# A fused block of retention and feed-forward on one core: the opening written out in a changed order, and filler matmuls in TensorE's waits

**Profile.** How to read it: one execution, slowest core, us unless ns; L and a number is a source line. 1 busy time by engine, 2 the same in 40 slices (tenths; PEclk the granted TensorE clock), 3 DMA queues, 4 the chain that set the end, 5 groups by cost and what they waited for, 6 DMA issues and landing times.

```text
span 757.7 us, 29146 instructions
## 1 busy us (share of the span) xinstructions
PE 730.6 (96%) x12093; PEld 643.4 (85%) x12093; DVE 605.7 (80%) x1273; ACT 462.8 (61%) x889; POOL 583.2 (77%) x641
## 2 busy tenths in 40 slices
PE   4699999999999999999999999999999999999986
PEld 3577888898889889888888988888898898889875
DVE  6788688978978787997879789797878978786555
ACT  4166556656665666656566666756666575656664
POOL 3668788887888887797778888888878987777651
PEclk9899999999999999999999999999999999999999
DMA  9422121211212221221212222222222212122101
GB/s 327 128 59 58 38 43 39 49 31 38 57 30 71 44 60 43 51 61 33 69 40 47 62 51 45 44 72 44 45 50 58 51 40 55 34 41 55 33 15 29
DMA packets 66402, 42.46 MB, mean 56 GB/s; under 512 B 38232, under 2 KB 55904, under 8 KB 66272
## 3 DMA queue, kind: packets, MB, share of 16 engines
q1 hardware_dynamic: 65552, 39.81, 22.6%
q10 hardware_dynamic: 720, 0.80, 0.3%
HBM read 11.22 MB, written 4.20 MB: 20 GB/s over the span
## 4 chain that ended last, share of the span: by engine, by line
PE 88%; POOL 3%; DVE 3%; ACT 2%; DMA 2%; issue 1%; SPq 1%; ACTq 0%; POOLq 0%; DVEq 0%
PE ring L310 51%; PE outs L310 14%; PE O_E L310 13%; PE ring L325 7%; PE O_O L310 2%; PE ring L349 2%; DMA consts<-in_const 1%; DMA v<-v_odd 1%; POOL gn_rstd L1185 1%; POOL qT L1169 0%; DVE swapped L912 0%; ACT y L678 0%; POOL rot_k L1175 0%; ACT normed L626 0%; DVE turned L907 0%
## 5 line engine op out<-in xcount | busy, mean ns | idle before, releaser
L1192 POOL TENSOR_TENSOR y<-y,gate 128x512 f32<-128x512 f32 x123 | 161.4, 1329 | 39.4 <-ACT y L678 39.4
L310 PEld LDWEIGHTS outs<-wo_gated,y 128*128 128x128 f32 x992 | 119.7, 192 | 6.5 <-POOL y L1192 1.9
L1175 POOL TENSOR_TENSOR rot_k<-rot_k,sin_k 128x256 f32<-128x256 f32 x128 | 99.4, 798 | 30.6 <-DVE sin_k L929 29.6
L310 PE MATMUL outs<-wo_gated,y 128*128 128x128 f32 x992 | 121.9, 276 | 1.1 <-POOL y L1192 1.0
L1185 POOL TENSOR_TENSOR gn_rstd<-gn_var,minus_half 128x8 f32<-128x8 f32 x64 | 105.3, 1645 | 5.0
L1169 POOL TENSOR_TENSOR qT<-qT,swapped 128x512 f32<-128x512 f32 x64 | 82.8, 1294 | 30.9 <-DVE swapped L912 30.7
L956 DVE TENSOR_REDUCE gn_sum<-N 128x4 f32<-128x512 f32 x118 | 75.3, 679 | 37.6 <-ACT N L666 37.6
L678 ACT ACTIVATE y<-ring,gn 128x512 f32<-128x512 f32 x126 | 90.8, 776 | 5.1 <-PE ring L325 5.1
L936 DVE TENSOR_TENSOR A<-ring,consts 128x256 f32<-128x256 f32 x128 | 48.1, 417 | 57.3 <-PE ring L310 57.2
L639 ACT ACTIVATE v_odd<-ring 128x512 f32<-128x512 f32 x64 | 38.3, 599 | 88.0 <-PE ring L310 88.0
L648 ACT ACTIVATE kT<-ring 128x512 f32<-128x512 f32 x64 | 38.2, 597 | 82.0 <-PE ring L325 82.0
(11 more groups left out here) (167 smaller groups left out, 2076.3 us busy)
## 6 DMA issues: line engine op xcount, KB each, us to landing
v<-v_odd SPq DMA_DIRECT2D x128, 128.0 KB, 2.3
k_odd<-rot_k SPq DMA_DIRECT2D x128, 64.0 KB, 2.2
X<-in_x SPq DMA_DIRECT2D x16, 256.0 KB, 3.0
out<-X SPq DMA_DIRECT2D x15, 256.0 KB, 2.6
key_tables<-in_const SPq DMA_DIRECT2D x7, 256.0 KB, 8.4
rotary_q<-in_const_q SPq DMA_DIRECT2D x2, 512.0 KB, 8.3
gates<-stored_rows SPq DMA_DIRECT2D x8, 128.0 KB, 3.2
N<-in_w_qkT SPq DMA_DIRECT2D x1, 512.0 KB, 4.6
```

What stands on the lines that cost most here:

```text
L310: return e.matmul(o, lhsT, rhs, start=start, stop=stop, skip_group_check=True)
L1175: done = e.tensor_tensor(turned[:, n, :, :], turned[:, n, :, :], sin[:, n, :, :], op)
L1192: e.tensor_tensor(y[:, n % NY, :], y[:, n % NY, :], gate[:, n % 2, :], ALU.mult).then_inc(sem["y"])
```

**Timings so far.**

| what | us |
|---|---|
| median of 3 runs | 760.28 (758.09 to 762.66) |
| the profiled execution, its own time | 759.5 |
| its span in the trace | 757.7 |

**Reference program.**

```python
mod = (_silu(L0_c) @ L0_wmod).reshape(L0_c.shape[0], 6, 1, -1)
sa, ca, ga, sb, cb, gb = (mod[:, 0], ..., mod[:, 5])
ga = (2 * (ga >= 0) - 1) * jnp.maximum(jnp.abs(ga), 0.25)      # gb the same
h = _layernorm(x, axis=-1) * (1 + ca) + sa
x = x + ga * attention(h)
h = _layernorm(x, axis=-1) * (1 + cb) + sb
x = x + gb * ffn(h)

def attention(x):
    q, k, v, g = x @ Wq.T, x @ Wk.T, x @ Wv.T, x @ Wg.T         # q, k rotated by position
    scores = (q @ k.T) * D ** (-0.5) * decay                    # causal, decay gamma_h ** (t - s)
    o = scores @ v
    o = (o - mean(o)) * rsqrt(var(o) + EPS) * gn_weight + gn_bias
    return (o * _silu(g)) @ Wo.T

def ffn(x):                                                     # x_prev: x one token earlier
    r = sigmoid((mu_r * x + (1 - mu_r) * x_prev) @ W_r.T)
    k = square(relu((mu_k * x + (1 - mu_k) * x_prev) @ W_k.T))
    return r * (k @ W_v.T)
```

**Modification.**

- The operations of the first steps are written out one by one on every engine; the loops over `steps` begin each operation where the written-out part left it.
- SyncE issues `swap_v(0)` before `swap_k(0)`, and `store_gates` after `swap_v(2)` instead of before it.
- GpSimd splits the gate weights (`split_w_g`, low part) after the statistics of the third norm instead of between `rotate_k(0)` and `rotate_q(3)`, and does `gate_weights(0, 0)` after `rotate_q(7)` instead of before it.
- ScalarE applies the third norm (`norm_apply(2, 0)`) after `copy_kT(3)` instead of before it.
- `mod_gates` writes `out_bank` instead of taking a ring bank; `attend` of chunks 1 and 3 waits until the rows are read.
- `keep_busy` issues filler matmuls whose results nobody reads: 12 narrow ones (float32, 128 columns) before the first query projection, 15 wide ones (float32r, 512 columns) before `project_v(0, 0)`, 7 wide ones before `scores(0)`, and 5 and 4 wide ones before the two last transposes.

```diff
             def mod_gates():
-                bank = take_bank("mod_gates", ("gate_clips", 3))
+                bank = bank_of["mod_gates"] = out_bank
...
+            def keep_busy(bank, n, wide):
+
+                data = wqk["hi"][:, 0:W] if wide else ident
+                for _ in range(n):
+                    matmul(bank[:, 0:W if wide else P], data[:, 0:P], data, True, True)
...
                 if i in SPARE:
+                    at.wait_ge("gate_clips", 3)
                     hold_heads(i)
...
             mod_columns()
+            transpose_n(0, 0)
+            keep_busy(out_bank, 12, False)
+            project_q(0)
+            project_q(1)
+            project_q(2)
+            project_k(0)
+            project_q(3)
+            project_v(0, 1)
+            keep_busy(out_bank, 15, True)
+            project_v(0, 0)
+            project_k(1)
+            transpose_n(1, 0)
+            transpose_k(0)
+            keep_busy(out_bank, 7, True)
+            scores(0)
+            state(0)
+            project_q(4)
+            project_v(1, 1)
+            mod_gates()
+            project_v(1, 0)
+            project_k(2)
+            transpose_k(1)
+            attend(0)
+            scores(1)
+            recall(0)
+            state(1)
...
+            at.wait_ge("n_O", NCHUNK)
+            keep_busy(O[1][:, :, :].rearrange("p n v -> p (n v)"), 5, True)
             last_transpose(0)
+            keep_busy(O[1][:, :, :].rearrange("p n v -> p (n v)"), 4, True)
             last_transpose(1)
...
+            copy_kT(3)
+            norm_apply(2, 0)
...
             norm_rstd(0, 0)
+            norm_rstd(1, 0)
+            rotate_q(0)
+            rotate_q(1)
+            rotate_q(2)
+            rotate_k(0)
+            rotate_q(3)
+            low_h(1)
+            rotate_k(1)
+            norm_rstd(2, 0)
+            split_w_g()
+            rotate_q(4)
...
+            rotate_q(7)
+            gate_weights(0, 0)
...
+            swap_v(0)
+            swap_k(0)
+            swap_k(1)
+            swap_v(1)
+            swap_k(2)
+            swap_v(2)
+            store_gates()
+            swap_k(3)
+            swap_v(3)
+            load_gates(0)
```

More of the change, by code:

```diff
@@ L541, in _ @@
             mod_columns()
+            transpose_n(0, 0)
[24 more added lines that the diff above has]
+            state(1)
+            project_q(5)
+            project_v(2, 1)
+            project_v(2, 0)
+            project_k(3)
+            transpose_k(2)
+            attend(1)
+            scores(2)
+            recall(1)
+            state(2)
+            project_q(6)
+            project_v(3, 1)
+            project_v(3, 0)
+            project_k(4)
+            free_heads(1)
+            transpose_k(3)
+            attend(2)
+            scores(3)
+            recall(2)
+            state(3)
+            project_q(7)
+            project_v(4, 1)
+            project_v(4, 0)
+            project_k(5)
+            transpose_n(2, 0)
+            transpose_k(4)
+            attend(3)
+            scores(4)
+            recall(3)
+            state(4)
+            project_q(8)
+            project_v(5, 1)
+            project_gate(0)
+            project_v(5, 0)
+            project_gate(1)
+            project_k(6)
+            free_heads(3)
             for step in steps:
@@ L546, in _ @@
                     turn_heads(i)
-                for i in due(step, 1, NCHUNK):
+                for i in due(step, 1, NCHUNK, 5):
                     transpose_k(i)
-                for i in due(step - 1, 1, NCHUNK):
+                for i in due(step - 1, 1, NCHUNK, 4):
                     attend(i)
-                for i in due(step, 1, NCHUNK):
+                for i in due(step, 1, NCHUNK, 5):
                     scores(i)
-                for i in due(step - 1, 1, NCHUNK):
+                for i in due(step - 1, 1, NCHUNK, 4):
                     recall(i)
-                for i in due(step, 1, NCHUNK):
+                for i in due(step, 1, NCHUNK, 5):
                     state(i)
@@ L560, in _ @@
                     project_ffn_out(g)
-                for m in due(step + 4, 1, NCHUNK):
+                for m in due(step + 4, 1, NCHUNK, 9):
                     project_q(m)
-                for i in due(step + 1, 1, NCHUNK):
+                for i in due(step + 1, 1, NCHUNK, 6):
                     project_v(i, 1)
-                for i in due(step - 4, 1, NCHUNK):
+                for i in due(step - 4, 1, NCHUNK, 1):
                     project_gate(2 * i)
-                for _ in due(step, 1, 1):
-                    mod_gates()
-                for i in due(step + 1, 1, NCHUNK):
+                for i in due(step + 1, 1, NCHUNK, 6):
                     project_v(i, 0)
@@ L572, in _ @@
                     transpose_n(g, 1)
-                for i in due(step - 4, 1, NCHUNK):
+                for i in due(step - 4, 1, NCHUNK, 1):
                     project_gate(2 * i + 1)
-                for i in due(step + 2, 1, NCHUNK):
+                for i in due(step + 2, 1, NCHUNK, 7):
                     project_k(i)
-                for g in due(step + 5, GC, NGROUP):
+                for g in due(step + 5, GC, NGROUP, 3):
                     transpose_n(g, 0)
@@ L584, in _ @@
                     project_ffn_k(LAST - 1)
[L585 to L588, removed]
             project_r(LAST - 1)
@@ L765, in _ @@
             round_h(0)
+            split_w_g()
+            split_w_v()
+            norm_apply(1, 0)
+            copy_v(0, 1)
+            copy_v(0, 0)
+            round_h(1)
+            copy_kT(0)
+            copy_v(1, 1)
+            copy_v(1, 0)
+            round_w_k()
+            copy_kT(1)
+            square(0, 0)
+            square(0, 1)
+            copy_v(2, 1)
+            copy_v(2, 0)
+            copy_kT(2)
+            scale_norm()
+            square(1, 0)
+            square(1, 1)
+            copy_v(3, 1)
+            copy_v(3, 0)
+            copy_kT(3)
+            norm_apply(2, 0)
+            square(2, 0)
+            square(2, 1)
+            copy_v(4, 1)
+            copy_v(4, 0)
+            round_h(2)
+            copy_kT(4)
+            square(3, 0)
+            square(3, 1)
+            copy_v(5, 1)
+            gate_silu(0)
+            copy_v(5, 0)
+            gate_silu(1)
+            copy_kT(5)
+            scale_head(0)
+            scale_head(1)
             for step in steps:
-                for _ in due(step + 14, 1, 1):
-                    split_w_g()
-                for i in due(step, 1, NCHUNK):
+                for i in due(step, 1, NCHUNK, 4):
                     square(i, 0)
-                for i in due(step, 1, NCHUNK):
+                for i in due(step, 1, NCHUNK, 4):
                     square(i, 1)
@@ L774, in _ @@
                     act_r(g)
-                for i in due(step + 2, 1, NCHUNK):
+                for i in due(step + 2, 1, NCHUNK, 6):
                     copy_v(i, 1)
-                for _ in due(step + 6, 1, 1):
-                    split_w_v()
-                for i in due(step - 3, 1, NCHUNK):
+                for i in due(step - 3, 1, NCHUNK, 1):
                     gate_silu(2 * i)
-                for i in due(step + 2, 1, NCHUNK):
+                for i in due(step + 2, 1, NCHUNK, 6):
                     copy_v(i, 0)
@@ L788, in _ @@
                     act_k(g)
-                for g in due(step + 6, GC, NGROUP, 1):
+                for g in due(step + 6, GC, NGROUP, 3):
                     round_h(g)
-                for _ in due(step + 1, 1, 1):
-                    round_w_k()
-                for g in due(step + 7, GC, NGROUP, 1):
+                for g in due(step + 7, GC, NGROUP, 3):
                     norm_apply(g, 0)
@@ L796, in _ @@
                     norm_apply(g, 1)
-                for i in due(step + 2, 1, NCHUNK):
+                for i in due(step + 2, 1, NCHUNK, 6):
                     copy_kT(i)
-                for i in due(step - 3, 1, NCHUNK - 1):
+                for i in due(step - 3, 1, NCHUNK - 1, 1):
                     scale_head(2 * i)
-                for i in due(step - 3, 1, NCHUNK - 1):
+                for i in due(step - 3, 1, NCHUNK - 1, 1):
                     scale_head(2 * i + 1)
-                for _ in due(step, 1, 1):
-                    scale_norm()
                 for g in due(step - 9, GC, LAST):
@@ L1071, in _ @@
             centre_w_v()
+            norm_stats(1, 0)
+            rotate_q(0)
+            split_w("w_v", raw_vc, wv)
+            rotate_q(1)
+            rotate_q(2)
+            rotate_k(0)
+            rotate_q(3)
+            full_h(1)
+            rotate_k(1)
+            norm_stats(2, 0)
+            mask(0, 1)
+            mask(0, 0)
+            add_state(0)
+            mod_gates()
+            rotate_q(4)
+            rotate_k(2)
+            mask(1, 1)
+            mask(1, 0)
+            add_state(1)
+            rotate_q(5)
+            norm_heads(0, 0)
```

(111 more changed lines are left out.)

**Predicted.** TensorE was taken to bound the steady part; opening and later terms summed to 5.2 us, less 0.5 for VectorE, so 760.3 less 4.7 gave 755.6 us, range 752.0 to 759.4.

**Effect.** The kernel needs nearly the same time, 0.34% less.

The changed kernel takes 756.88 us in the median of 20 executions, against 759.63 for 20 of the kernel before, 2.75 us less; the ratio is 0.9966 with a 95% interval of 0.9956 to 0.9977. The forecast was 4.7 us less.

What follows compares the result with a forecast made beforehand.

Steps and rivals of the forecast that it cites:

- a lead from the opening arrives whole: Steady part: TensorE is busy 200.00 of 200 us, so what the opening or tail saves should reach the end whole.
- By 33 us 2.6 us: Opening: filled TensorE gap (1.2 us) and odd values' exchange issued first (state(0) some 1.5 us earlier), overlapping, together 2.6 us.
- The store of the gate rows behind the exchange: Later term: storing gate rows behind the exchange of values saves 0.5 us.
- The third norm behind the turned keys: Later term: moving the third norm saves 0.3 us.
- The gate weights off the chain: Later term: taking the gate weights (1.24 us) off the chain saves 1.0 us.
- The tail: End of the kernel: running at a higher clock saves 0.8 us.
- The reserve of 0.5 for a busy VectorE: VectorE, busy 9.9 of 10 us from 35 to 45, may keep a little of the gain; 0.5 us taken off.
- filling that gap costs nothing as long as the fillers fit it: TensorE's 4.36 us idle at 22.66: free fillers give back some 0.2 us on each of six projections, 1.2 us.
- the strongest way to the other side: Fillers at the slow 0.43 spacing overrun in opening and tail: about 4.6 us more, 765 us; slower overall given 0.05.

Runs made afterwards that it cites:

- long fillers: Changed kernel with the opening's 12, 15 and 7 fillers made 6, 4 and 2 longer float32 ones, 44 fewer TensorE instructions: 755.63 us, ratio 0.9948 to the kernel before.

**Why the forecast had the direction right and the gain too large.**

**The main cause of the gain** is that TensorE, which is never idle in its steady part, gets there earlier, by the reordering and the higher clock together (granted clock 1.00 from 15 to 35 us, where it was 0.86 and 0.80). In a trace of 757.2 us the matmuls of the state start 1.8 us earlier in chunk 1 and 1.7 us earlier in chunk 57; the tail adds 0.6, and the profiled executions differ by 2.3 (759.5 and 757.2). The medians differ by 2.75. Both halves have a share: with the reordering alone the ratio to the kernel before was 0.9986, with the fillers alone 0.9987, with both 0.9961 on the same chip. Whether both together bring more than the sum (0.9973) the intervals do not tell, as that of both reaches to 0.9974. `state(0)` waits for two things. With the exchange issued first but the clock low it waits for the scores (it starts at 29.74 us); with full clock but the old order it waits for the exchange (28.79, its scores had started at 27.79); with both it starts at 27.97 in one trace (29.34 before), but at 28.78 in the other, no earlier than with the fillers alone.

**What bounds the kernel**: the forecast said that TensorE bounds the steady part, so that a lead from the opening arrives whole. That held: from chunk 6 to chunk 57 the lead changed from 1.64 to 1.68 us in the changed kernel, from 4.11 to 3.95 with long fillers.

**The terms.** By 33 us 2.6 us were expected; at chunk 1 the changed kernel led by 2.65 us in one trace and 1.83 in another. Right, if the second cause below is left out. The store of the gate rows behind the exchange was to bring 0.5; with fewer instructions in the fillers, where TensorE waited for no exchange in the opening, the lead went from 2.88 us at chunk 1 to 2.77 at chunk 2, so no gain shows. The third norm behind the turned keys was to bring 0.3; at chunk 3 the lead grew by 0.55. The gate weights off the chain were to bring 1.0; at chunk 4 the lead grew by 0.40. None of these three moves was run alone, so that each owns the growth at its place is argued. The tail was to bring 0.8 and was 0.62 shorter, but a kernel without fillers there was 0.63 shorter in one execution too, at full clock. The reserve of 0.5 for a busy VectorE shows in no row. With fewer instructions in the fillers the last addition comes 4.58 us earlier, close to the forecast 4.7: partly by luck, as errors cancel, since 0.39 us of it came between chunks 4 and 6, where a kernel with nothing but tiny matmuls added gained as much (0.55) without any reordering. It is also the fastest of five executions; their median, 755.63 us beside 759.19 for the kernel before, gains 3.6.

**The step that failed: "filling that gap costs nothing as long as the fillers fit it".** Fillers that fit have a cost too, and whether the first 12 fit was not worked out.

- The fillers move the instruction fetches. TensorE's instruction stream arrives in packets of 16 KB over the same DMA engines that carry the exchanges of odd values. The fillers add instructions, so that later fetches come earlier against the work. In the kernel before a fetch began 1.35 us after the first packet of the exchange of chunk 2, when its last packet had started; in two traces of the changed kernel it began 0.83 and 1.24 us after it. The exchange lands after 3.9 and 4.0 us instead of 2.3, and `state(2)` loses 1.2 to 1.5 us of the lead. Shown both ways: fillers that fill as much time with 44 instructions less made it land after 2.4 us, with `state(2)` 2.8 us ahead of the kernel before; 22 tiny matmuls of 0.69 us together, put into an idle wait at the start, brought it back to 4.1 us and the lead to 0.95; 20 such matmuls in the kernel before, with nothing else changed, delayed its `state(2)` by 1.5 us. Late exchanges rose from 2 of 64 to 18 and 21 of 63. In the steady part they cost TensorE nothing, as it has no wait there. By time alone the shortened fillers (0.9948, interval 0.9935 to 0.9960) are not told apart from the changed kernel (0.9961, 0.9947 to 0.9974); the loss is shown by the traces.
- The 12 narrow fillers ahead of the first projection do not fit. They took 3.8 us in one execution and 5.1 in another for a gap of 2.7, which they would fill at full clock, and the first projection started at 12.6 and 14.1 us instead of 12.0. In the second of them VectorE's first rotation started 0.9 us later than in the kernel before (15.15 and 14.29). It is what the forecast named as the strongest way to the other side, fillers at the slow spacing that overrun, but it worked out that overrun for the 15, the 7 and the nine of the tail, and in the opening those fitted (3.56 us in 4.4; the 7 took 1.86 where the wait had been 1.75). It did not work it out for the 12, the only ones that began slow: 0.21 us a pass until the clock rose, 0.11 behind it.

The gain fell short of the forecast by 1.95 us (4.7 less 2.75). The late exchange with its 1.2 to 1.5 us and the overrun with 0 to 0.9 are of that size; the split between them differs from one execution to another. They are not all of it: with fewer instructions in the fillers, where the exchange of chunk 2 was on time, the median still gained 1.1 us less than forecast, and the store and the gate weights brought less than forecast in its trace (none of 0.5, 0.40 of 1.0).

The Trainium skill, in "Runtime: NRT & Kernel Launch", section "Instruction fetch mechanics", says that an engine's stream is refilled in 16 KiB blocks of 256 instructions over a DMA queue, and that the cost of crossing from one block to the next is mostly hidden. The blocks agree: 96 packets of 16 KB on queue q8 for the 24,186 matmul and weight-load records of the kernel before, one for every 252. For a transfer beside it the fetch is not hidden: 86 of the 99 exchanges that met a fetch were late, 3 of the 408 others.

What stays open: why the exchanges of chunks 3 and 4 were late in one of two executions of the changed kernel (the fetch beside that of chunk 3 began 0.6 us earlier against it there; what moved it is not known), and why 1.5 us lost at chunk 2 by 20 tiny matmuls in the kernel before came out as a ratio of only 1.0005 (at most 1.0014, 1.1 us).

**What to carry to other kernels.**

Filler matmuls keep TensorE's clock only at a price that has two parts: their time, to be computed at the speed at which they will really start, and their instructions, which shift all later instruction fetches. Where a kernel waits on short DMAs in a fixed rhythm, look at whether a packet of the instruction queue runs beside the transfer that is waited for. Few long fillers shift the fetches less than many short ones; whether a shift helps depends on where the fetches lay, and here less than a tenth of a microsecond lay between a late exchange and one on time (1.24 and 1.31 us). Where two conditions hold one operation, lifting one can leave it where it was (with the reordering alone `state(0)` was not earlier), so such changes are to be measured alone and together.

**What the runs showed of the hardware.**

- A fetch of 16 KB took 0.9 to 1.8 us, and in 54 of 86 late exchanges the last few packets of the transfer started when it ended; the exchange of chunk 2, which took 2.3 us to land, then took 3.9 to 4.1. A fetch that began as the last packet started did no harm.
- 22 bf16 matmuls of 2 columns took 0.69 us, so TensorE's instruction stream can be moved at almost no cost in time.
- Twelve float32 matmuls of 128 columns took 3.8 to 5.1 us behind a wait of 6 us: the same instructions differ by 1.3 us from one execution to another, with the moment at which their spacing fell from 0.21 to 0.11 us (10.9 and 13.9 us). The granted clock read 1.00 on both sides of it.
- After a wait of 1.97 us for a late exchange the clock fell once, to matmuls of 0.63 instead of 0.39 us; after waits of 1.8 and 2.1 us in three other traces it did not.
